# One-column memsets between gathers, and blocks and copies dealt anew between VectorE and ScalarE, in an embedding tower

## The diff under test

Between two gathers GpSimd sets one column of `pace` three times, each time waiting for the one just made, instead of 640 columns once. The gather follows the last wait. VectorE makes (1,3), (3,1) and (3,3) in addition and (3,4) no longer, so 22 blocks and not 20; all seven of its chunk 1 come ahead of the first product, where three came ahead of the third product. ScalarE makes 20 blocks and not 22: 2, 1, 4, 6 and 7 for chunks 0, 1, 3, 5 and 7, where it was 2, 2, 5, 6 and 7. The copies stand elsewhere among them: copy 2 behind all four of chunk 3 (before: two of five), copy 3 behind two of chunk 5 (before: none), copy 4 behind all six of chunk 5 (before: three), copy 5 behind two of chunk 7 (before: none), copy 6 behind five of chunk 7 (before: three), copies 7 to 9 behind all.

```diff
@@ -62,8 +62,8 @@
 
 DVE_BEFORE = {
     (0, 0): 0, (0, 1): 0, (0, 2): 0, (0, 3): 0, (0, 4): 0, (0, 5): 0,
-    (1, 0): 0, (1, 1): 0, (1, 2): 0, (1, 4): 2, (1, 5): 2, (1, 6): 2,
-    (3, 0): 4, (3, 2): 4, (3, 4): 4,
+    (1, 0): 0, (1, 1): 0, (1, 2): 0, (1, 3): 0, (1, 4): 0, (1, 5): 0, (1, 6): 0,
+    (3, 0): 4, (3, 1): 4, (3, 2): 4, (3, 3): 4,
     (5, 0): 12, (5, 4): 13,
     (7, 0): 23, (7, 3): 25, (7, 6): 27,
 }
@@ -91,7 +91,7 @@
 ]
 
 
-_COPY_AFTER = [2, 4, 6, 9, 12, 15, 18, 22, 22, 22]
+_COPY_AFTER = [2, 3, 7, 9, 13, 15, 18, 20, 20, 20]
 ACT_STEPS = [step for n in range(len(ACT_ONES) + 1)
              for step in [('copy', J) for J in range(CHUNKS) if _COPY_AFTER[J] == n] + [('ones', q) for q in ACT_ONES[n:n + 1]]]
 
@@ -108,7 +108,7 @@
             PIECES[_first + _k * _count // HOT_K[_J]].append(('pick', ONES.index((_J, _k))))
 
 
-PACE = 640
+PACE = 3
 
 
 WARM_START, WARM_STATS, WARM_NORM = 22, 4, 3
@@ -138,7 +138,7 @@
         row_no = idx[:, n_idx:].bitcast(F32).rearrange("p (s k) -> p s k", s=2)
         x_rows = sb("x_rows", [P, len(GATHER_CHUNKS), BT, P])
         hot_ids = sb("hot_ids", [P, len(HOT_CHUNKS), CF * NB], U16)
-        pace = sb("pace", [P, PACE], U16)
+        pace = sb("pace", [P, 1], U16)
         hot_tbl = sb("hot_tbl", [P, TBL_BLOCKS, E])
         hot_ones = sb("hot_ones", [P, ONES_RING, CF, NB])
         one = sb("one", [P, 1])
@@ -285,9 +285,9 @@
                         at = (n * BT + t) * CF + c
                         if at:
 
-                            if at > 1:
-                                pool.wait_ge(s_pace, at - 1)
-                            nc.gpsimd.memset(pace[:, :], 1).then_inc(s_pace, 1)
+                            for link in range(PACE):
+                                nc.gpsimd.memset(pace[:, :], 1).then_inc(s_pace, 1)
+                                pool.wait_ge(s_pace, PACE * (at - 1) + link + 1)
                         pool.indirect_dma_start(
                             x_rows[:, n, t, E * c:E * c + E], None, dram[f"tbl_{ORDER[CF * J + c]}"],
                             bass.IndirectOffsetOnAxis(ap=idx[:, at:at + 1], axis=0),
```

## The program it belongs to

```python
e = jnp.stack([tbl_0[ids[:, 0]], ..., tbl_39[ids[:, 39]]], axis=1)   # 2048 x 40 x 32
xi = e[:, idx_i, :]; xj = e[:, idx_j, :]                             # 780 pairs
t = jnp.einsum('bpe,pef->bpf', xi, W)
p = jnp.einsum('bpf,bpf->bp', t, xj)
h = p @ dense_w + dense_b                                            # 16 columns
out = (h - mu) * jax.lax.rsqrt(var + 0.001) * gamma + beta
h = jnp.concatenate([out, dense_ctx], axis=1)
h = jnp.maximum(h @ W_top1 + b_top1, 0.0)
h = jnp.maximum(h @ W_top2 + b_top2, 0.0)
y = h @ W_top3
```

## The kernel as it stood

| | us |
|---|---|
| median of 3 timed runs | 125.94 (120.59 to 128.05) |
| profiled execution | 119.31 |
| its span, slowest core (0) | 117.8 |
| spans of the eight cores | 113.9 to 117.8 |
| busy on core 0: PE | 102.8 (87%) |
| DVE | 84.4 (72%) |
| POOL | 67.3 (57%) |
| ACT | 56.5 (48%) |

### Profiler output for the unedited kernel

The page is one execution under the profiler, slowest core; times in us unless marked ns, Lnnn a source line. Parts: engine busy times, 40 slices in busy tenths (PEclk is TensorE's granted clock), DMA queues, the critical chain, the costliest instruction groups (busy, mean ns, idle before and its releaser), DMA issues.

```text
span 117.8 us, 3367 instructions; the slowest of 8 cores (113.9 to 117.8 us)
## 1 busy us (share of the span) xinstructions
PE 102.8 (87%) x1283; PEld 58.5 (50%) x1283; DVE 84.4 (72%) x95; ACT 56.5 (48%) x66; POOL 67.3 (57%) x83
## 2 busy tenths in 40 slices
PE   4909787769779987799999999999999999998693
PEld 4905332435344553355645555455654565546491
DVE  2499676399409789239999956998999599943411
ACT  4491294899969999369999901001000100011213
POOL 0198989889898898988989898870000000000000
PEclk9985999999999999999999999999999999999999
DMA  0999970199703996024950002820000000000000
GB/s 20 197 255 259 308 262 12 13 182 250 272 9 74 162 252 210 9 15 140 333 188 8 16 6 22 221 45 6 6 3 6 0 0 0 0 6 0 0 6 0
DMA packets 5537, 11.11 MB, mean 94 GB/s; under 512 B 1905, under 2 KB 2962, under 8 KB 5394
## 3 DMA queue, kind: packets, MB, share of 16 engines
q1 hardware_dynamic: 4098, 10.21, 31.6%
q0 software_dynamic: 1280, 0.66, 4.3%
q10 hardware_dynamic: 144, 0.03, 0.1%
HBM read 10.89 MB, written 0.00 MB: 92 GB/s over the span
## 4 chain that ended last, share of the span: by engine, by line
PE 67%; issue 10%; ACT 10%; DMA 6%; DVE 4%; SPq 0%; ACTq 0%; DVEq 0%
PE t_ps L463 26%; PE h_ps L477 20%; PE plain_ps L431 14%; ACT hot_ones L324 8%; DMA hot_tbl<-hot_tables_dram 6%; DVE hot_ones L367 3%; PE t_ps L547 2%; ACT hot_ones L328 1%; PE t_ps L515 1%; PE plain_ps L443 1%; PE t_ps L508 1%; PE h_ps L547 1%; PE plain_ps L547 1%; ACT x_cols L315 1%; PE t_ps L533 1%
## 5 line engine op out<-in xcount | busy, mean ns | idle before, releaser
L383 DVE TENSOR_TENSOR prod<-t_ps,x_cols 128x1024 f32<-128x1024 f32 (+3 forms) x60 | 61.9, 1085 | 19.0 <-PE t_ps L463 15.4
L291 POOL DMA_INDIRECT x_rows<-tbl_dram,idx x40 | 40.5, 1011 | 11.1 <-POOL pace L290 6.3
L463 PE MATMUL t_ps<-x_cols,w 32*128 32x256 f32 x420 | 40.4, 405 | 2.1 <-issue 1.1
L463 PEld LDWEIGHTS t_ps<-x_cols,w 32*128 32x128 f32 x420 | 24.8, 183 | 17.1 <-issue 16.7
L431 PE MATMUL plain_ps<-hot_ones,hot_tbl 128*32 128x256 f32 x336 | 24.5, 401 | 7.8 <-DMA hot_tbl<-hot_tables_dram 2.9
L477 PE MATMUL h_ps<-prod,dw 128*16 128x256 f32 x420 | 29.3, 382 | 0.0
L290 POOL MEMSET pace<- 128x640 uint16 x39 | 26.7, 685 | 0.0
L328 ACT ACTIVATE hot_ones<-hot_ones,one 128x1024 f32<-128x1024 f32 x22 | 25.3, 1149 | 2.0
L324 ACT ACTIVATE hot_ones<-hot_ids,idx 128x1024 f32<-128x1024 uint16 x22 | 25.0, 1137 | 1.6 <-DMA idx<-ids_in_dram 1.6
L367 DVE TENSOR_SCALAR hot_ones<-hot_ids,idx 128x1024 f32<-128x1024 uint16 x20 | 19.7, 1031 | 2.8 <-DMA idx<-ids_in_dram 2.8
L431 PEld LDWEIGHTS plain_ps<-hot_ones,hot_tbl 128*32 128x32 f32 x336 | 11.8, 115 | 17.9 <-issue 13.2
(11 more groups left out here) (43 smaller groups left out, 23.0 us busy)
## 6 DMA issues: line engine op xcount, KB each, us to landing
hot_tbl<-hot_tables_dram SPq DMA_DIRECT2D x4, 512.0 KB, 6.9
hot_ids<-hot_ids_dram SPq DMA_DIRECT2D x5, 256.0 KB, 3.3
w<-w_dram SPq DMA_DIRECT2D x1, 1216.0 KB, 7.0
w<-w_dram SPq DMA_DIRECT2D x1, 832.0 KB
x_rows<-tbl_dram,idx POOLq DMA_INDIRECT x40
hot_tbl<-hot_tables_dram SPq DMA_DIRECT2D x1, 640.0 KB
dw<-dw_dram SPq DMA_DIRECT2D x1, 592.0 KB
w<-w_dram SPq DMA_DIRECT2D x1, 576.0 KB
```

The lines of the kernel that those rows point to most:

```text
L291: pool.indirect_dma_start(x_rows[:, n, t, E * c:E * c + E], None, dram[f"tbl_{ORDER[CF * J + c]}"], bass.IndirectOffsetOnAxis(ap=idx[:, at ...
L383: nc.vector.tensor_tensor(prod[:, o % PROD_RING, 0:n, :], slots_of(o), xj, ALU.mult).then_inc(s_prod, 1)
L463: last = nc.tensor.matmul(t_ps[:, o % T_RING, r % 2, slot, :], w[rows, W_BLOCK0[J] + I, :], x_cols[rows, I, :], start=True, stop=True, til ...
```

## A guess before measuring

Up to about 50 us a chain between ScalarE, TensorE and VectorE bounds the kernel, then TensorE without idle time; 119.3 + 2 + 1.3 = 122.6 us profiled, about 123.5 from the lowest timed run, range 119.5 to 128.5.

## On the chip

New time over old: 1.133, so slower.

| | before | after |
|---|---|---|
| median of 10 timed runs, us | 120.26 | 134.02 |
| ratio | | 1.133 (95% interval 1.128 to 1.138) |
| profiled execution, us | 119.31 | 133.28 |
| span of the slowest core, us | 117.8 | 131.6 (core 7) |
| PE busy on it, us | 102.8 | 106.3 |

Ratios leave out the executions in which one die ran slower than the other or the time lay well above the fastest, and medians don't, so the two can differ. The kernel became 13% slower. Of the 13.8 us of span, 10.3 are idle time of TensorE and 3.5 are the same matmuls taking longer.

The account below looks back on a forecast made before the run.

Parts of the forecast that it names:

- Three short memsets take about 0.5 us and count nothing: GpSimd between gathers: three short memsets, estimated 0.5 us, replace a 685 ns memset plus 0.17 us gap; no effect on the time.
- Chunk 2's rows stay ahead of the late copy: GpSimd's gathers for chunk 2: rows arrive before copy 2, forecast at 28.4 us, so the new memsets count nothing.
- The late copies 2 and 4 leave TensorE idle some 5 and 2.5 us and cost 2 us at 50 us: ScalarE's copies at 28.4 and 44.5 us idle TensorE before the picks of chunks 3 and 5; about 2 us left at 50 us.
- the gain that was counted: First half, chunk 1: VectorE's thirteen blocks in a row bring copy 1 at 19.0 us, not 20.8.
- 1 to 1.5 us for the clock: TensorE after its idle times before the picks of chunks 3 and 5: lower granted clock costs 1 to 1.5 us.
- The last step of the sum: Whole kernel: from 122.6 us for the profiled kind of run to about 123.5, using the lowest timed run of 120.6.
- The strongest way to the other side: Copies don't end last; only earlier copy 1 and vanished waits count (1.8 + 1.35 us), end near 117; faster given 0.13.

## Review

### Why the prediction was right about the direction and wrong about the size

The prediction was 123.5 us with a range of 119.5 to 128.5, slower being the likeliest; measured were 134.02 us, 13.3% over the kernel before. The direction came out as forecast, but in the main not for the reason forecast: the prediction had all of the loss come from ScalarE's copies and none from the gathers. The main cause of the measured outcome is the wait that now stands between GpSimd's last memset and the gather behind it: it makes GpSimd stand idle 0.77 us ahead of each gather, not 0.17. With nothing but such a wait added to the old kernel and its memset of 640 columns, the kernel took 134.97 us; with GpSimd's new part alone it took 133.47 us, a ratio of 1.131, against 1.133 for the whole change.

In what follows a block is a one-hot block, the picks of a chunk are TensorE's matmuls with its blocks, copy 2 is ScalarE's copy of chunk 2 out of PSUM, and a turn is the time from one gather of GpSimd to the next.

**Three short memsets take about 0.5 us and count nothing.** This is the step that failed. The memsets themselves were priced well (0.56 us where nothing disturbs them), but the gap of 0.17 us behind them was left out of the new turn or taken as unchanged. It grew to 0.77, so the turn of a gather went from 1.77 to 2.27 us instead of shrinking, and the last gather from 78.0 to 100.1 us (39 turns of 0.5 us make 19.5 of these 22.1 us). Nothing was said of the last chunk at all: its rows were used at 91.3 us before, 13 us after the last gather was issued, so the slack looked ample; a gather 22 us later used it up. From those rows to the end the kernel still needs what it needed, 26.5 us before and 29.0 after, and that sets the end.

The reason for the gap, as far as the runs show it: where the only wait in a turn is for a memset that ended a turn earlier, the gather follows the memset at 0.15 to 0.19 us, with 640 columns as with one. Where a wait is met only within the turn, the gather starts some 0.77 us after that wait is met: 0.77 us behind the memset when it waits for that memset, and 0.58 behind it when only the memset itself waits for the one before (0.58 and a third of the 0.56 us that three memsets take make 0.77, an estimate). The reading that fits all of these is that start-up work of the gather, which otherwise runs ahead under earlier instructions, stands bare behind such a wait. The Trainium skill, "GPSIMD Engine Reference", section "Instruction dispatch", says that an instruction's completion holds back what waits on its semaphore and not the next GpSimd instruction; the two gaps, 0.17 us without a wait on the memset and 0.77 us with one, agree with that. What the 0.77 us consists of, no run here shows.

**Chunk 2's rows stay ahead of the late copy.** They did not: TensorE waited for them 7.51 us, until 28.65. In the kernel before it took them up at 21.71 us on core 4, after a wait of 1.1 us, and their last gather was issued at 19.11 us on core 0; it is issued at 26.13 us now, and these 7 us use up the room that a copy at 28.4 us left. Three turns of the first eight cost over 3 us each, since three short memsets beside VectorE's blocks took 1.85 to 1.91 us instead of 0.56. The prediction had no term for that. With a single memset of one column between gathers, that memset took 0.55 us beside the blocks and 0.12 us elsewhere, so each memset pays, however short, and three in turn pay three times. VectorE's blocks became shorter meanwhile, 769 ns in the mean against 1031. The Trainium skill, "SBUF — State Buffer", section "SBUF: two separate sides", has VectorE and GpSimd share a pair of ports: a VectorE instruction in a two-port mode and a GpSimd instruction exclude each other there, the first to start holds the pair for its whole duration, and the other waits. Both changes of duration agree with it in direction; that these blocks run in such a mode, no run here shows.

**The late copies 2 and 4 leave TensorE idle some 5 and 2.5 us and cost 2 us at 50 us.** The mechanism was right, and hidden in the measured kernel by the late rows; the size was not. With GpSimd's part put back, copy 2 came at 28.70 us (28.4 foretold), TensorE idled 5.20 and 3.27 us (5 and 2.5 foretold), and the kernel took 126.37 us, a ratio of 1.077. With the copies then put back too it took 117.13 us, 0.995. So late copies cost 8 us and more, where 2 us and 1.3 for the clock were put in. Copy 4 came at 47.10 us and not at 44.5, the copy of chunk 5 at 56.76, against 50.99 on core 0 of the kernel before and 47.11 on its core 4. Part of the shortfall is the core that was read: core 0 had waited 2.85 us for the first table, and the gain that was counted, copy 1 at 19.0 instead of 20.8, was there already on core 4, with copy 1 at 18.90 before and at 19.29 with the copies late.

**1 to 1.5 us for the clock.** Mis-sized. After the idle of 5.20 us the picks of chunk 3, 32 matmuls, took 3.64 us instead of 1.93, and the granted clock was 0.55 from 29 to 36 us; after the second idle sixteen matmuls on `t_ps` took 2.09 instead of 1.15 us. With the reductions behind them, 1.43 instead of 0.83 and 1.33 instead of 0.83 us, such rows add up to 1.71 + 0.60 + 0.94 + 0.50 = 3.8 us over the two idles, where at most 1.5 was put in. That sum comes from rows; no run held the clock up with the copies late, so its share apart from the waits is not measured by itself. (The last step of the sum, from 122.6 us to 123.5 by the lowest timed run, comes to 123.9 when it is added up; nothing hangs on it.)

**Why the two causes don't add.** Late copies and late rows of chunks 2 and 4 hold up TensorE in the same places (about 29 and 47 us), and the last gather, which copies can't move, sets the end. Each hides the other's cost: 1.077 and 1.131 alone, 1.133 together. Without the wait behind the last memset the changed kernel took 125.76 us, and TensorE still waited 11.4 us for the rows of chunks 2 and 4: the end had left the gathers, their cost in the first half had not gone.

The strongest way to the other side was an end near 117 us if the copies weren't what ends last. With the copies and GpSimd's part as before and only the new blocks, the kernel took 117.13 us, but beside 117.8 us for the kernel before: the number met is of another baseline, and the gain of 3 us that it stood for is 0.5%.

### What to carry to other kernels

A wait that is met only just ahead of an indirect DMA costs more than its own length: price the idle row between the two instructions anew, and not only the instruction that was exchanged. Follow a slower turn to its last use, 40 turns on, however much slack its first uses have. Before a saving is counted, look whether a second core of the same profile still has it to give: here the gain of 1.8 us was one core's late start. Where two changes delay the same waiting engine, undo each alone: here one looked harmless beside the other and was worth 8%. When an engine has to both copy out what others wait for and prepare what they want later, place the copy ahead.

### What the runs showed of the hardware that was not expected

- The memset of 640 columns keeps the gathers apart, and without that one die of two fell far behind, in each of three executions (168.39 to 171.05 us). With one column and the old waits a turn fell to 1.21 us. On core 7 single picks came 1.5 to 2.2 us apart with no releaser in the profile (18.64, 20.13 and 22.31 us), ScalarE stood 54.75 us ahead of the copy that needs these picks, and TensorE 42.4 us behind that copy, while the other die's cores took 112 us. What holds these cores back, and why on one die, stays open.
- On the undisturbed die of that run the spans were 111.9 to 112.6 us, against 113.9 to 117.8 us in the profile before; on its core 0 VectorE's blocks took 755 ns and the last gather was issued at 55.7 us.
- A block of VectorE that took 1031 ns in the mean beside memsets of 640 columns took 769 ns beside memsets of one column, with no change to the block. With the memset of 640 columns kept and only the gathers' turn lengthened to 2.36 us it took 908 ns.
